# A fused attention and routed feed-forward block: full-float32 router blocks, biases in the mask pass, a ones-column attention chain, the attention row as a product, and new engine orders

### What does this kernel compute?

```
x = L0_attn_x                                  # (8, 1024, 256) float32
xn = layernorm(x)                              # over the 256 features, no scale
# attention part: linear attention, 32 heads of 8 features
q, k, v = split(xn @ Wqkv.T + bqkv)
a = einsum('bthd,bshd->bhts', q, k)            # no softmax
ctx = einsum('bhts,bshd->bthd', a, v)
ctx = groupnorm(ctx, per head over 8 features and all tokens) * gn_w + gn_b
attn = ctx @ out_w.T + out_b
# feed-forward part: one of 9 paths chosen for each token
m = k0 * xn[t-1] + k1 * xn[t] + k2 * xn[t+1]
scores = tanh(m @ Wo1 + bo1) @ Wo2 + bo2
p = argmax(scores)                             # first of the largest
h = m @ W1[p] + b1[p]                          # 64 features
y = h @ W2[p] + b2[p]
ffn = layernorm(xn + y) * gamma + beta
out = x + attn + ffn
```

### Which lines change?

Routers and one more block of the first product (`FULL`) run as unsplit float32 products, with no wait for split operands. `b1` is added in the mask pass; the path's mask is made ahead (`keep`), and the products that folded `b1` into a path bias are gone. The Gram matrix gets a column of ones, so that token sums come with it; centring moves from TensorE to VectorE; one product with query and value weights together replaces the value product, the query sums and one of the two map forms, and the quadratic form is taken over 128 columns of a narrower product. The attention's bias row is added by a ones-row product in `attention`, and VectorE adds the attention result for all four pairs; ScalarE's copies and GpSimd's bias and final additions are gone. Even tiles are normalised on ScalarE, not on VectorE; the input loads are issued in another order without the wait ahead of `w1`; and all engine lists are in a new order. The core of the diff, waits and many list entries left out:

```diff
-    ORDER = [(0, LAST), (0, 0), (0, 1), (1, LAST), (0, 2), (0, 3), (1, 0), (1, 1), (1, 2), (1, 3)]
-    MASKS = [0, 1, 2, 4, 3, 5, 6, 7, 8, 9]
+    ORDER = [(0, LAST), (0, 0), (0, 2), (0, 3), (0, 1), (1, LAST), (1, 0), (1, 1), (1, 2), (1, 3)]
+    FULL = ((0, LAST), (0, 0), (1, LAST))
+    MASKS = list(range(10))
...
-        ps_h = [bank[i] for i in (5, 6, 0, 1, 5, 6, 5, 6, 5, 6)]
+        ps_h = [bank[i] for i in (5, 6, 0, 1, 3, 5, 6, 5, 6, 5)]
...
-            sp.dma_start(x_sb[:, pair(0), :], x_dram[0]).then_inc(x_in[0], 16)
-            sp.dma_start(early_sb[:, :], early).then_inc(early_in, 16)
-            sp.dma_start(x_sb[:, pair(2), :], x_dram[2]).then_inc(x_in[2], 16)
-            sp.wait_ge(x_in[2], 16)
+            sp.dma_start(x_sb[:, 0, :], x_dram[0][:, 0, :]).then_inc(x_in[0], 16)
+            sp.dma_start(x_sb[:, pair(1), :], x_dram[1]).then_inc(x_in[1], 16)
+            sp.dma_start(x_sb[:, pair(3), :], x_dram[3]).then_inc(x_in[3], 16)
             sp.dma_start(w1_sb[:, :, :], w1).then_inc(w1_in, 16)
-            sp.dma_start(late_sb[:, :], late).then_inc(late_in, 16)
+            sp.dma_start(late_sb[:, 0:HEAD], late[:, 0:HEAD]).then_inc(route_in, 16)
             sp.dma_start(attn_w_sb[:, :, :], attn_w).then_inc(attn_w_in, 16)
+            sp.dma_start(late_sb[:, HEAD:], late[:, HEAD:]).then_inc(late_in, 16)
             sp.dma_start(w2_sb[:, :, :], w2).then_inc(w2_in, 16)
...
+            normalise_even(0)
+            normalise_even(1)
             transposed(0)
-            act.wait_ge(early_in, 16)
             w1_high(0)
+            normalise_even(2)
             transposed(1)
             center(0)
+            normalise_even(3)
             transposed(2)
+            transposed(3)
+            center(1)
+            attention_high(0)
+            router(0)
             w1_high(1)
-            transposed(3)
             mixed_high(0, 0)
             mixed_high(0, 1)
-            center(1)
-            w1_high(2)
-            router(0)
             mixed_high(1, 0)
-            mixed_high(1, 1)
...
-                nc.vector.scalar_tensor_tensor(hm[0:r, m % SLOTS, :], chosen[0:r, g, :], feature_rank[0:r, j:j + 1],
-                                               ps_h[n][0:r, :], ALU.is_equal, ALU.mult).then_inc(masked, 1)
+                nc.vector.scalar_tensor_tensor(hm[0:r, m % SLOTS, :], ps_h[n][0:r, :], b1_col[0:r, j:j + 1],
+                                               kept[0:r, j, :], ALU.add, ALU.mult).then_inc(masked, 1)
...
+                dve.wait_ge(gram_done, 1)
+                sums = ps_gram[:, D:D + P + 2:P + 1]
+                nc.vector.tensor_scalar(minus_mean[:, :], sums, -1.0 / S, None, ALU.mult)
+                nc.vector.tensor_copy(tok_sum[:, :], sums).then_inc(tok_sum_ready, 1)
+                for c in range(DC):
+                    nc.vector.tensor_copy(gram_qv[:, c, :, P], ps_gram[:, D + (P + 1) * c:D + (P + 1) * c + 1]
+                                          .to_broadcast([P, 2 * DC]))
+            def centre_gram():
+                dve.wait_ge(sum_rows_ready, 1)
+                dve.nop(nofuse=True)
+                nc.vector.scalar_tensor_tensor(gram[:, 0, :], sum_rows[:, :], minus_mean[:, 0:1], ps_gram[:, 0:D],
+                                               ALU.mult, ALU.add).then_inc(gram_upper_ready, 1)
+                nc.vector.scalar_tensor_tensor(gram[:, 1, P:D], sum_rows[:, P:D], minus_mean[:, 1:2],
+                                               ps_gram[:, D + 1:D + 1 + P], ALU.mult, ALU.add).then_inc(gram_upper_ready, 1)
...
             def attention_row():
                 dve.wait_ge(row_done, 1)
-                nc.vector.tensor_tensor(attn_row[:, :], ps_row[:, 0:D], row_bias[:, :], ALU.add)\
-                    .then_inc(attn_row_ready, 1)
+                dve.wait_ge(prep_ready, 1)
+                link(nc.vector.tensor_tensor(attn_row[:, :], ps_row[0:ROW_PARTS, 0:D], row_bias[:, :], ALU.add))
+                link(nc.vector.tensor_copy(row_parts[:, :], attn_row[:, :]))
+                nc.vector.tensor_tensor(row_parts[32:33, :], attn_row[32:33, :], row_parts[32:33, :].bitcast(F32),
+                                        ALU.subtract).then_inc(attn_row_ready, 1)
...
+            def take_attention(p):
+                dve.wait_ge(attn_ready, p + 1)
+                nc.vector.tensor_tensor(x_sb[:, pair(p), :], halves(ps_attn[p]), x_sb[:, pair(p), :],
+                                        ALU.add).then_inc(attn_taken, 1)
+            def combine(p):
+                dve.wait_ge(dve_done, after["u", p])
+                dve.wait_ge(attn_taken, p + 1)
                 dve.wait_ge(z_rstd_ready, p + 1)
                 dve.nop(nofuse=True)
                 for t in range(2 * p, 2 * p + 2):
-                    last = nc.vector.scalar_tensor_tensor(x_sb[:, t, :], z[:, p % 2, t % 2, :], z_rstd[:, t:t + 1],
+                    last = nc.vector.scalar_tensor_tensor(out_sb[:, t, :], z[:, p % 2, t % 2, :], z_rstd[:, t:t + 1],
                                                           x_sb[:, t, :], ALU.mult, ALU.add)
-                last.then_inc(combined, 1)
...
+                    if p == PAIRS - 1 or t % 2 == 1:
+                        last.then_inc(out_ready, 1)
...
             token_sum()
-            mix(1)
-            dve.wait_ge(late_in, 16)
-            sum_parts()
             choose(0)
-            mean_value()
-            constants()
-            bias_blocks()
+            attention_low(0)
+            value_mean()
+            centre_gram()
+            keep(0)
+            keep(1)
+            mask(0)
+            key_bias()
+            keep(2)
+            w2_last_low()
+            mask(1)
+            keep(3)
+            mask(2)
             path_rows(0)
-            mask(0)
-            mask(1)
-            path_biases()
-            mask(2)
+            keep(4)
+            mask(3)
+            mask(4)
...
             matrix_low()
+            path_rows(1)
             attention_row()
-            combine(0, after_0)
-            after_1 = z_moments(1, z_rows(1))
-            combine(1, after_1)
-            after_2 = z_moments(2, z_rows(2))
-            after_3 = z_rows(3)
-            combine(2, after_2)
-            after_3 = z_moments(3, after_3)
-            final(2, parts=1)
-            combine(3, after_3)
-            final(3, parts=2)
+            z_moments(0)
+            z_rows(1)
+            z_moments(1)
+            take_attention(0)
+            combine(0)
+            z_rows(2)
+            take_attention(1)
+            z_moments(2)
+            combine(1)
+            z_rows(3)
+            z_moments(3)
+            take_attention(2)
+            combine(2)
+            take_attention(3)
+            combine(3)
...
-            def bias_products():
-                for j in range(NJ):
-                    r = DM if j == LAST else P
-                    for at in (DM, RL):
-                        last = mm(ps_bias[at:at + E, 0:D], b1_blocks[0:r, j, :], w2_sb[0:r, j, :],
-                last.then_inc(bias_done, 1)
...
+            def hidden_full(n):
+                g, j = ORDER[n]
+                bank_free(n)
+                for c in range(DC):
+                    last = mm(ps_h[n][:, :], w1_sb[:, c, chunk(j)], xm[:, g, c, :], start=(c == 0), stop=(c == DC - 1))
+                last.then_inc(h_ready, 1)
...
-                    last = split_mm(ps_attn[p][:, D * t:D * (t + 1)],
-                                    [(xnT_hi[:, c, toks], xnT_lo[:, c, toks], attn_hi[:, c, :], attn_lo[:, c, :])
-                                     for c in range(DC)])
+                    split_mm(ps_attn[p][:, D * t:D * (t + 1)],
+                             [(xnT_hi[:, c, toks], xnT_lo[:, c, toks], attn_hi[:, c, :], attn_lo[:, c, :])
+                              for c in range(DC)], ended=False)
+                    last = mm(ps_attn[p][:, D * t:D * (t + 1)], row_ones[:, :], row_parts[:, :], start=False, stop=True)
...
-                        mm(ps_chain[:, D * m:D * (m + 1)], gram[:, c, chunk(m)], wqkvT[:, c, 2 * D:3 * D],
-                           start=(c == 0), stop=False)
-                    last = mm(ps_chain[:, D * m:D * (m + 1)], sum_rows[:, 0, chunk(m)], v_parts[:, :], start=False,
-                              stop=True)
-                last.then_inc(gram_v_done, 1)
+                        last = mm(ps_gram_qv[m][:, :], gram[:, c, chunk(m)],
+                                  wqkvT.rearrange("p c (a n) -> p c a n", n=D)[:, c, 0:3:2, :],
+                                  start=(c == 0), stop=(c == DC - 1))
+                    last.then_inc(gram_qv_done, 1)
...
-                        mm(ps_chain[:, chunk(m)], wqkvT[:, c, D + P * m:D + P * (m + 1)], gram_v[:, c, chunk(m)],
-                           start=(c == 0), stop=False)
-                    last = mm(ps_chain[:, chunk(m)], bk_parts[:, chunk(m)], v_parts[:, chunk(m)], start=False, stop=True)
```

(140 more changed lines are left out.)

433 lines of the change are left out of this document (223 added, 210 removed).

### Where does the old version spend its time?

How to read it: one execution, slowest core, us unless ns; L and a number is a source line. 1 busy time by engine, 2 the same in 40 slices (tenths; PEclk the granted TensorE clock), 3 DMA queues, 4 the chain that set the end, 5 groups by cost and what they waited for, 6 DMA issues and landing times. The chain is left out here.

```text
span 81.9 us, 1158 instructions; the slowest of 8 cores (78.2 to 81.9 us)
## 1 busy us (share of the span) xinstructions
PE 67.4 (82%) x402; PEld 55.8 (68%) x402; DVE 61.8 (76%) x148; ACT 28.3 (35%) x59; POOL 42.1 (51%) x41
## 2 busy tenths in 40 slices
PE   4980499993995599999999995999999999999100
PEld 1320498992864566388998965998899999999000
DVE  2008994197699999287999797899942998999980
ACT  1500040996836212908839950330350000041000
POOL 0003686329963800321996396616699908145810
PEclk9999555899999956999999999999999999999995
DMA  0793079999800000000000000000000000000373
GB/s 2 161 259 126 0 228 283 239 289 363 325 23 4 0 8 0 0 0 4 0 0 0 0 0 0 8 0 0 0 0 0 0 0 8 0 0 0 128 254 131
DMA packets 2917, 5.82 MB, mean 71 GB/s; under 512 B 224, under 2 KB 2400, under 8 KB 2784
## 3 DMA queue, kind: packets, MB, share of 16 engines
q1 hardware_dynamic: 2368, 5.23, 20.8%
q10 hardware_dynamic: 544, 0.52, 2.4%
HBM read 4.70 MB, written 1.05 MB: 70 GB/s over the span
## 5 line engine op out<-in xcount | busy, mean ns | idle before, releaser
L308 POOL TENSOR_TENSOR hm_lo<-hm,hm_hi 128x512 fp32r<-128x512 f32 (+1 forms) x10 | 13.6, 1364 | 13.5 <-ACT hm_hi L420 13.5
L420 ACT ACTIVATE hm_hi<-hm 128x512 fp32r<-128x512 f32 (+1 forms) x10 | 6.1, 627 | 9.2 <-DVE hm L607 9.2
L885 PE MATMUL ps_bank<-xm_hi,w_hi 128*128 128x512 f32 x20 | 9.2, 460 | 0.0
L837 PE MATMUL ps_bank<-w_hi,hm_hi 128*128 128x256 f32 x32 | 9.2, 287 | 0.0
L837 PE MATMUL ps_bank<-w_lo,hm_hi 128*128 128x256 f32 x32 | 9.0, 281 | 0.0
L837 PE MATMUL ps_bank<-w_hi,hm_lo 128*128 128x256 f32 x32 | 9.0, 280 | 0.0
L887 PE MATMUL ps_bank<-xm_hi,w_lo 128*128 128x512 f32 x20 | 8.5, 423 | 0.0
L743 DVE SCALAR_TENSOR_TENSOR x_sb<-z,z_rstd,x_sb 128x256 f32<-128x256 f32 x8 | 7.0, 917 | 1.8 <-issue 1.4
L873 PE MATMUL ps_bank<-xn 128*128 128x256 f32 (+1 forms) x32 | 8.0, 401 | 0.0
L873 PEld LDWEIGHTS ps_bank<-xn 128*128 128x128 f32 x32 | 6.9, 245 | 0.9
L535 DVE SCALAR_TENSOR_TENSOR xm<-xnT,early_sb,xm 128x512 f32<-128x512 f32 x4 | 4.7, 1222 | 3.6 <-ACT xm L397 3.6
(11 more groups left out here) (144 smaller groups left out, 170.2 us busy)
## 6 DMA issues: line engine op xcount, KB each, us to landing
w_sb<-w SPq DMA_DIRECT2D x2, 640.0 KB, 10.0
attn_w_sb<-attn_w SPq DMA_DIRECT2D x1, 1280.0 KB, 12.9
late_sb<-late SPq DMA_DIRECT2D x1, 935.0 KB, 9.3
out<-x_sb SPq DMA_DIRECT2D x3, 256.0 KB, 2.2
x_sb<-x ACTq DMA_DIRECT2D x2, 256.0 KB, 5.9
x_sb<-x SPq DMA_DIRECT2D x2, 256.0 KB, 5.8
out<-x_sb SPq DMA_DIRECT2D x2, 128.0 KB, 1.8
early_sb<-early SPq DMA_DIRECT2D x1, 73.0 KB, 5.4
```

What stands on the lines that cost most here:

```text
L308: nc.gpsimd.tensor_tensor(hm_lo[g][0:r, j, :], hm[0:r, m % SLOTS, :], hm_hi[g][0:r, j, :].bitcast(F32), ALU.subtract).then_inc(hm_lo_ready, 1)
L420: nc.scalar.activation(hm_hi[g][0:r, j, :], hm[0:r, m % SLOTS, :], ACT.Copy).then_inc(hm_hi_ready, 1)
L837: last = mm(ps, a, r, start=(i == 0 and not started), stop=(i == len(todo) - 1 and ended))
L885: mm(ps_h[n][:, :], w1_hi[:, c, chunk(j)], xm_hi[:, g, c, :], start=(c == 0), stop=False)
```

### How fast was the old version?

| what | before |
|---|---|
| time, median of 3 runs (lowest to highest) | 84.02 us (83.89 to 84.27) |
| profiled execution: its time / span of its slowest core | 83.93 us / 81.9 us |
| spans of the 8 cores | 78.2 to 81.9 us |
| TensorE busy (PE) | 67.4 us, 82% |
| VectorE busy (DVE) | 61.8 us, 76% |
| ScalarE busy (ACT) | 28.3 us, 35% |
| GpSimd busy (POOL) | 42.1 us, 51% |
| last matmul ends at / last VectorE instruction ends at | 76.1 us / 79.5 us |
| float32r product 128x256 in the split runs, start to start | 0.12 us |
| float32r product 128x512, start to start | 0.23 us |
| float32 product 128x256 of `output_map` (two instructions), start to start | 0.43 us |

### What was expected?

From about 20 us on, TensorE was taken as the bound. About 2 us from products, 2 us from waits and 1.5 us at the end made 5 us; less 0.5 us for new waits gave 79.5 us, range 76.8 to 82.8 us.

### What happened to the run time?

The kernel now needs 3.5% more time.

The changed kernel takes 86.99 us (median of 6 runs, 86.33 to 87.89) against 83.94 us (6 runs, 83.25 to 84.27) of the kernel before. The ratio is 1.0349, with a 95% interval of 1.0286 to 1.0413: it is 3.5% slower.

The account below looks back on a forecast made before the run.

Parts of the forecast that it names:

- 1.0 us for eight ones-row products: TensorE's attention stage: the eight added products with the ones row were to cost 1.0 us together.
- The expected gain of the middle: Before the last stage: TensorE's products net about 2 us shorter, and its waits about 2 us shorter.
- 2.4 + 1.7 + 1.4 less 0.9 + 2 + 1.0: TensorE: bias products, query sums with half the maps, quadratic form out; three float32 blocks, wider products, ones-row products in.
- half a microsecond taken off for new waits: Deduction of 0.5 us from the 5 us gain, for waits between reordered lists and a nearly full VectorE.
- half of the other waits go: TensorE: with the centring wait, half its other waits vanish, about 2 us; keep passes take most of that relief back.
- the centring wait: TensorE's 1.75 us pause before the Gram centring, where VectorE is late, was to go.
- My strongest way to the slow side: Middle: VectorE becomes the bound, TensorE waits at each mask and loses clock; 85.5 us. Slower by over 0.5%: chance 0.09.
- earlier loads: Loading w1 earlier was one reason given for the waits falling by about 2 us.
- The end of the kernel: After TensorE's last product: one addition and one combining pass, 0.7 and 0.9 us, replace 3.4 us; about 1.5 us less.
- The keep passes: VectorE: ten passes at 0.25 us each, taking back most of the relief from shorter waits.

### Why was the prediction wrong?

The prediction was 79.5 us, range 76.8 to 82.8 us; the kernel took 86.99 us and was slower than the one before. Two steps failed: the price of the eight ones-row products, and the waits in the middle, where about 4 us were to be won and none were left before the last stage. The first is why the kernel is slower than before. But with it mended the kernel was still at 1.0044, which is 84.3 us, 4.8 us above the forecast and outside its range.

**The main cause of the slowdown.** The step that failed was "1.0 us for eight ones-row products", a price of 0.12 us for each, taken from the split products around them. They cost 0.50 us each, 4.0 us in all, in the stage where TensorE is busy all the time. The new product had 33 rows in both operands among neighbours of 128. TensorE lost 0.08 us before it, 0.20 us after it and 0.10 us at the next product. With the same product over 128 rows, 95 of them zeros, all steps were 0.12 us and the kernel took 1.0044 times the time of the one before (0.9974 to 1.0113), not 1.0349 times (1.0286 to 1.0413). So the row count of these eight products makes the changed kernel slower: 2.6 of the 2.9 us that the ratio of 1.0349 stands for. What TensorE does in the lost time no row shows; the weight load of the 33-row product starts 0.31 us after the one before it, where 0.12 us is usual, and the next load again 0.31 us later. The Trainium skill, in "TensorEngine Tiling (Array Packing)", section "Key Properties", says that a change of the array's tiling mode drains TensorE. The steps of 0.20, 0.32 and 0.22 us around each such product would fit that, but no row shows the mode, so this cause of the lost time is not shown.

**The expected gain of the middle, about 4 us.** The prediction had products shorter by about 2 us (its own terms, 2.4 + 1.7 + 1.4 less 0.9 + 2 + 1.0, give 1.6 us, and 5 us is the sum with that) and waits shorter by 2 us, with half a microsecond taken off for new waits. The products went about as forecast: from `hidden(2)` to the first `ffn` product the changed kernel takes 24.9 us, of which 4.1 us are waits and, as an estimate from 5.3 busy us at half clock, 2.6 us the clock, which leaves 18.2 us. The kernel before takes 23.9 us there, with 1.0 us of wait and by the same estimate 1.7 us of clock (it was at half from 28.7 to 31.7 us), which leaves 21.2 us. The step that failed was "half of the other waits go", with half a microsecond for new ones: the 3 us saved on products went to 3.1 us more of waits and about 0.9 us more of halved clock, so that the stretch takes 1.0 us longer. It began 1.7 us earlier, since the centring wait of 1.75 us no longer stands ahead of it; that lead was gone by the time both kernels had the output row and the products up to `ffn(1, 0)` behind them. GpSimd ran five passes in one unbroken row (32.64 to 38.90 us), and a VectorE pass of 0.5 us that began in it took 4.39 us. It held back the mask that frees the bank of the key products, and TensorE stood still for 3.50 us. After that, the granted clock was at half, as this window row of the changed kernel shows (the clock is third from the end; 0.50 is 1.2 GHz, 1.00 is 2.4 GHz):

```profile
41.00:46.50 5.50, 5.31 (x26) 5.04 (x26) 2.19 (x10) 1.60 (x4) 0.02 (x1) 0.50 0.00 0
```

The key and query products took 3.57 us there, and 1.89 us at full clock when the wait was away. All eight cores have the wait (3.33 to 3.50 us) and a lowered clock in this window (0.50 to 0.83). My strongest way to the slow side had TensorE waiting at each mask because VectorE is full. It was one wait, and VectorE was not full but blocked: moving the pass away gave the same wait (4.37 us) to the pass behind it, and with all such passes done ahead of GpSimd's row, or after it, it was gone. The Trainium skill, in "SBUF — State Buffer", section "Who interferes with whom", says that VectorE and GpSimd share a pair of ports, that a VectorE `tensor_scalar` in a two-port mode contends with GpSimd for it, as does an instruction with two SBUF inputs with a GpSimd instruction that reads SBUF, and that the later one blocks for the whole of the other's instruction. The runs agree on who is hit: the kept masks and path rows are, the masks that read PSUM are not (0.73 to 0.75 us each on all cores of the runs looked at). On how long they agree only in part. The kept mask that began within the row's first pass waited for that one pass (1.22 us in all); the pass that began within the second waited not for one instruction of GpSimd but for the rest of the row.

**What the wait is worth.** With the 128-row product and VectorE's passes put ahead of GpSimd's row or behind it, the key products came 3.4 us earlier than with the 128-row product alone, counted on each kernel's slowest core from `hidden(5)`. From there on the cores part. On three of eight TensorE's clock fell to half once more, after new waits of 1.72 us for the head blocks and 0.50 us for the query columns; on the slowest core 1.3 us of the 3.4 us were left at the last product. Over all eight cores the median gain was 2.7 us. The time is that of the slowest core. By the timeline, about 0.9 us of the wait for the head blocks was made by the new order itself (an estimate), which put two passes between the second choice and these blocks. The kernel with the 128-row product, this order and the front mended took 0.9946 times the time of the one before (0.9902 to 0.9991), 0.8 us below the run with 128 rows alone, though the two intervals still overlap. In its profiled execution three cores kept the full clock and needed 42.9 to 43.0 us from `hidden(5)` to the last product, the slowest 46.0 us. A second wait of the same kind stayed in all runs: `gn_shift`, a pass over two columns, takes 3.2 to 3.3 us beside three GpSimd passes, and the output map of the changed kernel waits 0.75 us behind it. VectorE's and GpSimd's timelines of the changed kernel:

```profile
52.53 3.25 DVE L719 TENSOR_TENSOR gn_shift<-ctx_cols,head_avg 128x2 f32<-128x2 f32 x1
```

```profile
51.98 3.79 POOL L308 TENSOR_TENSOR hm_lo<-hm,hm_hi 64x512 fp32r<-64x512 f32 x3
```

So the kernel with all of this mended is held at 0.9946 at least in part by the clock of its slowest cores. What would keep that clock up, and what `gn_shift`'s wait is worth, no run shows.

**The front.** I counted earlier loads as a gain. The first transpose did start 0.7 us earlier, but the list put the path biases, which wait for a load and then take 1.69 us, ahead of the last `x_offset`, and TensorE stood 2.04 us at the last transposes. With the path biases moved behind it, this wait was 0.16 us on the slowest core; what that is worth in time stays open. VectorE's timeline of the changed kernel:

```profile
11.28 1.69 DVE L578 CAST w_hi<-late_sb 9x256 fp32r<-9x256 f32 x2 [1.08 <-DMA late_sb<-late]
13.00 0.42 DVE L580 TENSOR_TENSOR w_hi<-late_sb,w_hi 9x256 fp32r<-9x256 f32 x1
13.46 0.16 DVE L540 SCALAR_TENSOR_TENSOR x_shift<-x_mv,x_rstd 128x2 f32<-128x2 f32 x1
```

**What was right.** The end of the kernel: I expected about 1.5 us less between the last product and VectorE's last instruction, and it was 1.7 us (1.7 where 3.4 stood), with combining passes of 0.88 us for two and none stretched. The keep passes, put at 0.25 us, came close: 0.34 us each for 128 rows where nothing blocks them.

### What carries over to other kernels?

Price a new matmul by a neighbour of its own shape, and if there is none, count the change of shape on both sides: one product over 33 rows in a stream of 128-row products cost 0.50 us, and padded with zeros to 128 rows 0.12 us. When engine lists are put in a new order, put the VectorE passes that read and write only SBUF ahead of GpSimd's rows of passes or after them; one that begins inside a row can stand until the row ends, and moving it alone hands the wait to the next. Don't put them where TensorE waits for what follows them, either. The masks, which read one operand from PSUM, ran during such a row at full speed. And look at all cores before putting a price on a wait: the same edit left 2.7 us on the median core and 1.3 us on the slowest.

### What did the runs show of the hardware that I had not expected?

- The cost of an unlike row count lies mostly after the product: 0.08 us before, 0.20 us after it, and 0.10 us at the second product behind.
- A VectorE pass that began within GpSimd's second pass of a row of five did not get in between the passes that followed: it took 4.39 us in the changed kernel, and the pass in its place 4.37 us. One that began within the row's first pass did get in (1.22 us for 0.34 us of work), and so did a pass of the path choice at 23.02 us (0.2 us of work, 1.28 us measured), which began within the second pass of another row. What decides that isn't settled.
- After waits of 1.72 and 0.50 us TensorE's clock was at half for some 3 us, though in the 13 us before them it had stood only 0.24 us. On five of the eight cores of the same execution the clock stayed full; what sets them apart no run shows.
